# 104 chunks of edges in place of 112 in a graph network on one core

## What was changed

The edges are cut into 104 chunks of 3847. The sorted lists are padded to a multiple of 8 in place of 64, so 3848 in place of 3584. A tile then has 52 pairs, in ten units of four and four units of three; the quarters have 16, 16, 14 and 6 pairs in place of 16, 16, 16 and 8. An eviction and a stretch of row buffers is as long as its unit. Otherwise the diff replaces computed positions by `PAIR_AT` and `QUARTER_AT`.

```diff
-    C = 112
+    C = 104
     EW = -(-E // C)
     LAST = E - (C - 1) * EW
     HELD = P - 32
-    SORTED = -(-EW // 64) * 64
+    SORTED = -(-EW // 8) * 8
     J = -(-C // 2)
-    NU = -(-J // UJ)
-    JP = NU * UJ
+    NU = 2 * -(-J // (2 * UJ))
     UQ = -(-NU // NQ)
-    QC = UQ * UJ * 2
+    FULL = J - NU * (UJ - 1)
+    PAIR_AT = [u * UJ - max(u - FULL, 0) for u in range(NU + 1)]
+    QUARTER_AT = [PAIR_AT[min(q * UQ, NU)] for q in range(NQ + 1)]
...
     def pairs_of(u):
-        return range(u * UJ, min(u * UJ + UJ, J))
+        return range(PAIR_AT[u], PAIR_AT[u + 1])
...
+    def slots_of_quarter(q):
+        return slice(2 * QUARTER_AT[q] * SLOTS, 2 * QUARTER_AT[q + 1] * SLOTS)
+
+    def n_slots(q):
+        return slots_of_quarter(q).stop - slots_of_quarter(q).start
...
-            return t.rearrange("p (c x) -> p c x", x=run)[:, at // run:at // run + 2 * blocks - 1:2, :]
+            return t[:, 0:t.shape[1] // run * run].rearrange("p (c x) -> p c x", x=run)[:, at // run:at // run + 2 * blocks - 1:2, :]
...
-            rows = sb("rows", [P, ring, UJ, width], F16, scope=scope)
+            rows = sb("rows", [P, J if r == 0 else ring * UJ, width], F16, scope=scope)
...
+            def rows_of_unit(u, b):
+                at = PAIR_AT[u] if r == 0 else (u + NU * b) % ring * UJ
+                return rows[:, at:at + len(pairs_of(u)), :]
...
-                            hot = src1[q][:, (u - q * UQ) * (UJ // 2) + k // 2, :, k % 2]
-                            row = rows[:, (u + NU * b) % ring, k, :]
+                            hot = src1[q][:, (j - QUARTER_AT[q]) // 2, :, j % 2]
+                            row = rows_of_unit(u, b)[:, k, :]
...
-                        nc.scalar.activation(rows[:, (u + NU * b) % ring, 0:n, 0:2 * H], cut(ps_rows[(u + NU * b) % 4][:])[:, 0:n, :],
+                        nc.scalar.activation(rows_of_unit(u, b)[:, :, 0:2 * H], cut(ps_rows[(u + NU * b) % 4][:])[:, 0:n, :],
                                              ACT.Copy).then_inc(rows_ready, 1)
...
-                        nc.vector.tensor_scalar(dst1[q][:, 0:n * SLOTS], lanes[q][:, 0:n * SLOTS], lane_no[:, 0:1], None,
+                        nc.vector.tensor_scalar(dst1[q], lanes[q], lane_no[:, 0:1], None,
                                                 ALU.is_equal).then_inc(dst1_ready, 1)
...
-                        pairs_now = len(units) * UJ // 2
-                        nc.vector.tensor_tensor(src1[q][:, 0:pairs_now],
+                        pairs_now = (QUARTER_AT[q + 1] - QUARTER_AT[q]) // 2
+                        nc.vector.tensor_tensor(src1[q][:],
```

More of the change, by code:

```diff
@@ L146, in build @@
     J = -(-C // 2)
-    NU = -(-J // UJ)
-    JP = NU * UJ
+    NU = 2 * -(-J // (2 * UJ))
     UQ = -(-NU // NQ)
-    QC = UQ * UJ * 2
-    assert ROUNDS > 1 and P >= C >= NT and C > HELD and 0 < LAST <= EW and (P - C) * EW <= E and E % P == 0 and J == JP and NU % 2 == 0 and N * P < 1 << 22 and H == 64 and NT % 2 == 0 and NU > (NQ - 1) * UQ and UQ >= LAG and N >= P
+    FULL = J - NU * (UJ - 1)
+    PAIR_AT = [u * UJ - max(u - FULL, 0) for u in range(NU + 1)]
+    QUARTER_AT = [PAIR_AT[min(q * UQ, NU)] for q in range(NQ + 1)]
+    assert ROUNDS > 1 and P >= C >= NT and C > HELD and 0 < LAST <= EW and (P - C) * EW <= E and E % P == 0 and PAIR_AT[NU] == J and 0 <= FULL <= NU and all(at % 2 == 0 for at in QUARTER_AT) and NU % 2 == 0 and N * P < 1 << 22 and H == 64 and NT % 2 == 0 and NU > (NQ - 1) * UQ and UQ >= LAG and N >= P
     HA = H + 2
@@ L232, in build @@
         edge_sums = sb("edge_sums", [P, NT, 2])
[L235 to L241, removed]
+        src_lane = sb("src_lane", [P, NT, J], F16)
+        attr_room = sb("attr_room", [P, NT * max(J, H)])
+        attr_slot = attr_room[:, 0:NT * J].rearrange("p (s j) -> p s j", s=NT)
+        planes = sb("planes", [P, 2, SORTED + 4 * NT])
+        dst1, lanes = [[planes[:].rearrange("p v n -> p (v n)").bitcast(F16)[:, at:at + 2 * J * SLOTS][:, slots_of_quarter(q)]
+                        for q in range(NQ)] for at in (0, 2 * J * SLOTS)]
         assert 4 * J * SLOTS <= 4 * SORTED and NT * SLOTS <= 2 * J * SLOTS
@@ L799, in fetch_some_lanes @@
         def fetch_some_lanes(engine, s, r, q):
[L801 to L804, removed]
+            plain(engine.dma_start(lanes[q], lanes_dram[bass.ds(s, 1), slots_of_quarter(q)]
+                                   .broadcast_to([P, n_slots(q)]))).then_inc(lanes_in_of[r][q], 16)
         spread_scope = ctx.enter_context(ExitStack())
@@ L814, in build @@
         room = late[:].rearrange("p v n -> p (v n)")
-        assert 3 * ROOM * SLOTS + ROOM * JP // 2 <= room.shape[1] and NT * SLOTS // 2 <= 2 * SORTED
+        assert 3 * ROOM * SLOTS + ROOM * J // 2 <= room.shape[1] and NT * SLOTS // 2 <= 2 * SORTED
         apart = [room[:, b * ROOM * SLOTS:(b + 1) * ROOM * SLOTS].rearrange("p (s k) -> p s k", s=ROOM) for b in range(2)]
@@ L818, in build @@
         lanes16 = pairs.rearrange("p n v -> p (n v)")[:, 0:NT * SLOTS // 2].bitcast(F16).rearrange("p (s k) -> p s k", s=NT)
-        attr_high = room[:, 3 * ROOM * SLOTS:3 * ROOM * SLOTS + ROOM * JP // 2].bitcast(F16).rearrange("p (s j) -> p s j", s=ROOM)
+        attr_high = room[:, 3 * ROOM * SLOTS:3 * ROOM * SLOTS + ROOM * J // 2].bitcast(F16).rearrange("p (s j) -> p s j", s=ROOM)
         start_i = sb("start_i", [P, NB], I32, scope=spread_scope)
@@ L823, in build @@
                         for k in range(2)]
-        assert 2 * (LAST // SLOTS - 1) > NT and 2 * NT <= 1024
+        assert 2 * (LAST // SLOTS - 1) > NT
         check = sb("check", [P, 6], scope=spread_scope)
         over = sb("over", [6, 4], scope=spread_scope)
-        attr_two = attr_room[:].bitcast(F16)[:, 0:2 * NT * JP].rearrange("p (s j v) -> p s j v", s=NT, v=2)
+        attr_two = attr_room[:].bitcast(F16)[:, 0:2 * NT * J].rearrange("p (s j v) -> p s j v", s=NT, v=2)
         ps_src = [ps(f"ps_src{b}", [P, 512], scope=spread_scope) for b in range(2)]
@@ L1017, in sums_round @@
             rz, tn, cand = [sb(name, [P, 2, n], scope=scope) for name, n in (("rz", 2 * H), ("tn", H), ("cand", H))]
-            src1 = [sb(f"src1{q}", [P, UQ * UJ // 2, P, 2], F16, scope=scope) for q in range(NQ)]
+            src1 = [sb(f"src1{q}", [P, (QUARTER_AT[q + 1] - QUARTER_AT[q]) // 2, P, 2], F16, scope=scope) for q in range(NQ)]
             more = r + 1 < ROUNDS
@@ L1070, in put_attr @@
             def put_attr(engine, s, q):
-                units = units_of(q)
                 wait(engine, scattered, done_with(s, q))
[L1074 to L1077, removed]
+                at = slice(QUARTER_AT[q], QUARTER_AT[q + 1])
+                plain(nc.gpsimd.tensor_copy(rows[:, at, 2 * H:2 * H + 2],
+                                            attr_two[:, bass.ds(s, 1), at, :]
+                                            .rearrange("p o j v -> p (o j) v"))).then_inc(attr_put, 1)
+            def rows_of_unit(u, b):
+                at = PAIR_AT[u] if r == 0 else (u + NU * b) % ring * UJ
+                return rows[:, at:at + len(pairs_of(u)), :]
             def done_with(s, q):
@@ L1203, in gather @@
                                         ps_rows[(u + NU * b) % 4][half * SLOTS:(half + 1) * SLOTS, k * 2 * H:(k + 1) * 2 * H],
-                                        dst1[q][:, (c - q * QC) * SLOTS:(c - q * QC + 1) * SLOTS], rows_of[r % 2][:, c, :],
+                                        dst1[q][:, (c - 2 * QUARTER_AT[q]) * SLOTS:(c - 2 * QUARTER_AT[q] + 1) * SLOTS], rows_of[r % 2][:, c, :],
                                         start=True, stop=True)
@@ L1400, in one_hots @@
                     def one_hots(s, q):
-                        n = min((q + 1) * QC, 2 * J) - q * QC
                         dve.wait_ge(lanes_in[q], 16 * s + 16)
                         wait(dve, gathered, done_with(s, q))
-                        nc.vector.tensor_scalar(dst1[q][:, 0:n * SLOTS], lanes[q][:, 0:n * SLOTS], lane_no[:, 0:1], None,
+                        nc.vector.tensor_scalar(dst1[q], lanes[q], lane_no[:, 0:1], None,
                                                 ALU.is_equal).then_inc(dst1_ready, 1)
                         wait(dve, scattered, done_with(s, q))
-                        units = units_of(q)
-                        pairs_now = len(units) * UJ // 2
-                        nc.vector.tensor_tensor(src1[q][:, 0:pairs_now],
+                        pairs_now = (QUARTER_AT[q + 1] - QUARTER_AT[q]) // 2
+                        nc.vector.tensor_tensor(src1[q][:],
                                                 iota_units[:].rearrange("p (o l) k -> p o l k", o=1)
                                                 .broadcast_to([P, pairs_now, P, 2]),
-                                                src_lane[:, bass.ds(s, 1), units[0] * UJ:(units[-1] + 1) * UJ]
+                                                src_lane[:, bass.ds(s, 1), QUARTER_AT[q]:QUARTER_AT[q + 1]]
```

(4 more changed lines are left out.)

## The program it belongs to

```python
h = jnp.maximum(_layernorm(x, axis=-1), 0.0)
# in each round t, with row = src and col = dst:
m_input = jnp.concatenate([h[col], h[row], edge_attr], axis=1)
messages = m_input @ msg_W[t].T + msg_b[t]
agg = jax.ops.segment_sum(messages, row, num_segments=h.shape[0])
h = _gru_cell(agg, h, gru_Wih[t], gru_bih[t], gru_Whh[t], gru_bhh[t])
# at the end: x + h
```

## The kernel as it stood

| | |
|---|---|
| time, median of 3 runs | 2347.46 us (2345.25 to 2348.11) |
| profiled execution, its time and its span | 2346.05 us, 2344.4 us |
| mean granted TensorE clock | 0.978 |
| busy over the span: PE, DVE, ACT, POOL | 68%, 92%, 83%, 33% |
| 0 to 640 us (edges in, sort, norms): PE, DVE, ACT busy | 5.73, 585.06, 382.60 us |
| 640 to 700 us (slots taken out of the sorted lists) | 32.22, 38.95, 32.16 us |
| 800 to 1400 us (loop of the first round) | 587.27, 574.17, 578.33 us |
| DMA share in 800 to 1400 us and 1660 to 2260 us | 0.69, 0.73 |

### Profiler output for the unedited kernel

How to read it: one execution, slowest core, us unless ns; L and a number is a source line. 1 busy time by engine, 2 the same in 40 slices (tenths; PEclk the granted TensorE clock), 3 DMA queues, 4 the chain that set the end, 5 groups by cost and what they waited for, 6 DMA issues and landing times. The chain is left out here.

```text
span 2344.4 us, 126633 instructions
## 1 busy us (share of the span) xinstructions
PE 1585.9 (68%) x46870; PEld 1494.7 (64%) x46870; DVE 2148.5 (92%) x3237; ACT 1953.9 (83%) x4429; POOL 776.3 (33%) x1245
## 2 busy tenths in 40 slices
PE   0000000000057899999999999958999999999996
PEld 0000000000037799999999999948999999999996
DVE  6999999999368899999999999958999999999995
ACT  3776895564057899999999999959999999999996
POOL 1000000000464566666666666611222222222222
PEclk9999999999968999999999999979999999999998
DMA  5100000210345666667676776556677767777763
GB/s 109 40 0 0 0 0 10 69 23 22 110 104 176 210 221 232 235 237 236 236 234 230 237 234 238 200 166 218 228 246 250 245 246 246 249 246 246 247 245 118
DMA packets 176136, 400.91 MB, mean 171 GB/s; under 512 B 73500, under 2 KB 77506, under 8 KB 175572
## 3 DMA queue, kind: packets, MB, share of 16 engines
q1 hardware_dynamic: 117047, 202.53, 27.3%
q0 software_dynamic: 57296, 195.19, 24.8%
q10 hardware_dynamic: 1708, 2.10, 0.3%
HBM read 384.73 MB, written 14.67 MB: 170 GB/s over the span
## 5 line engine op out<-in xcount | busy, mean ns | idle before, releaser
L1303 ACT ACTIVATE rows<-ps_rows 128x512 f16<-128x512 f32 x2744 | 1436.2, 647 | 55.4 <-PE ps_rows L1202 47.4
L1409 DVE TENSOR_TENSOR src<-iota_units,src_lane 128x2048 f16<-128x2048 f16 (+1 forms) x784 | 861.2, 1099 | 32.1 <-PE ps_sum L1222 16.1
L1224 PE MATMUL ps_sum<-rows,src 128*64 128x132 f16 x10976 | 588.5, 222 | 11.5 <-issue 6.8
L1202 PE MATMUL ps_rows<-rows_next,planes 128*64 128x128 f16 x10976 | 558.1, 219 | 37.2 <-DVE planes L1404 23.0
L1202 PE MATMUL ps_rows<-rows_now,planes 128*64 128x128 f16 x10976 | 567.9, 219 | 20.2 <-DVE planes L1404 9.5
L1222 PE MATMUL ps_sum<-src,rows 128*64 128x128 f16 x10976 | 571.5, 221 | 5.3 <-issue 4.7
L1404 DVE TENSOR_SCALAR planes<-planes,lane_no 128x2048 f16<-128x2048 f16 (+1 forms) x784 | 532.0, 679 | 7.2 <-DMA planes<-lanes_dram 6.9
L1202 PEld LDWEIGHTS ps_rows<-rows_now,planes 128*64 128x64 f16 x10976 | 433.5, 109 | 39.8 <-ACT rows L1303 14.2
L1202 PEld LDWEIGHTS ps_rows<-rows_next,planes 128*64 128x64 f16 x10976 | 420.1, 110 | 59.5 <-DVE planes L1404 23.6
L890 PE MATMUL ps_src<-ident,late 112*64 112x112 f32 x98 | 21.2, 393 | 608.1 <-DVE late L962 588.3
L1224 PEld LDWEIGHTS ps_sum<-rows,src 128*64 128x64 f16 x10976 | 417.3, 110 | 19.5 <-issue 9.6
(11 more groups left out here) (203 smaller groups left out, 2048.1 us busy)
## 6 DMA issues: line engine op xcount, KB each, us to landing
planes<-lanes_dram POOLq DMA_DIRECT2D x294, 512.0 KB, 4.6
planes<-lanes_dram SPq DMA_DIRECT2D x291, 512.0 KB, 4.6
planes<-lanes_dram POOLq DMA_DIRECT2D x98, 256.0 KB, 4.1
planes<-lanes_dram SPq DMA_DIRECT2D x97, 256.0 KB, 4.0
rows_now<-parts_dram SPq DMA_DIRECT2D x112, 32.0 KB, 1.7
rows_next<-parts_dram SPq DMA_DIRECT2D x112, 32.0 KB, 3.8
parts_dram<-rows_now SPq DMA_DIRECT2D x1, 3136.0 KB, 16.2
sorted_dram<-planes SPq DMA_DIRECT2D x1, 3136.0 KB, 11.7
```

Of the source, the lines that this page charges most:

```text
L1202: last = nc.tensor.matmul(ps_rows[(u + NU * b) % 4][half * SLOTS:(half + 1) * SLOTS, k * 2 * H:(k + 1) * 2 * H], dst1[q][:, (c - q * QC) * ...
L1224: last = nc.tensor.matmul(ps_sum[b][at, 0:width], hot[:, at], row, start=(j == 0), stop=(j == J - 1))
L1303: nc.scalar.activation(rows[:, (u + NU * b) % ring, 0:n, 0:2 * H], cut(ps_rows[(u + NU * b) % 4][:])[:, 0:n, :], ACT.Copy).then_inc(rows_r ...
L1409: nc.vector.tensor_tensor(src1[q][:, 0:pairs_now], iota_units[:].rearrange("p (o l) k -> p o l k", o=1) .broadcast_to([P, pairs_now, P, 2] ...
```

## Measured

Run time stayed within half a per cent, down by 0.37%.

On the first chip the changed kernel took 2340.31 us (median of 10 runs) where the kernel before took 2347.78: a ratio of 0.9963, 95% interval 0.9949 to 0.9978, so about 8.7 us less by the ratio. One of the ten runs of the changed kernel was slow (2437.92 us), and the ratio leaves it out. Two later chips gave 0.9999 (0.9986 to 1.0012) and 0.9972 (0.9957 to 0.9987). The gain is small, and two large terms stand behind it.

A forecast was written before the change was run, and what follows sets the result against it. VectorE was taken to bound the sort, and TensorE, VectorE and ScalarE together the tile loops, where the engine that gains least decides. 2347 + 60 - 76 = 2331, say 2332 us, range 2306 to 2364.

The forecast's parts named there:

- 60 us more for the sort of longer lists: Sort at the start, on VectorE: more columns, 96 more small instructions and longer word-building passes add 60 us.
- 73 us less for the loops over the tiles: Tile loops: the engine that gains least saves 0.37 us a tile, times 196 tiles, so minus 73 us.
- 3 us less for small loads and transposes: Fewer window loads and narrower transposes were to give perhaps 3 us.
- The price taken for the small instructions: Sort: 96 more instructions for ends of 8 columns, at about 0.15 us each, 14 us.
- 43 us for the columns: Sort: lists of 3848 add 132 columns to each of 312 instructions at 1.04 ns a column, 43 us.
- 3 us for longer passes ahead of the sort: Ahead of the sort: longer word-building passes add about 3 us.
- The case that the forecast feared: Sort: small steps expose latency between dependent VectorE instructions, adding 75 us; loops give only 65 us: 2357 us; slower 0.27.
- the engine that gains least: Tile loops: with three engines busy 98% or more, the smallest gain decides; VectorE's, 0.34 to 0.40 us a tile.
- the 0.4 of the forecast: Tile loops, ScalarE: four of fourteen evictions lose a quarter of their columns, about 0.4 us a tile.
- where the forecast had 0.5: Tile loops, TensorE: drops 16 of some 234 matmuls a tile, about 0.5 us.

## Afterwards

### Why the prediction was right in direction and too large in size

The forecast was 2332 us, 15.5 us less than before, as a sum of three terms: 60 us more for the sort of longer lists, 73 us less for the loops over the tiles, and 3 us less for small loads and transposes. Measured were 8.7 us less on the first chip, about 6.6 less on another and nothing on a third. Both large terms were some 5 us too large, and 8 us more for the write between the stages were not in the sum.

**The main cause.** The change trades a longer stretch ahead of the loops for shorter loops, and both are nearly the same size. In three traces of each kernel the first one-hot of the loops comes at 714.7, 711.4 and 708.9 us before and at 773.3, 777.3 and 778.2 us after: 64.6 us later on the mean, and 63 us where executions are compared that begin alike (below). From there to the end the kernel before takes 1629.7, 1634.3 and 1629.4 us and the changed one 1566.5, 1560.0 and 1566.0: 67.0 us less. Runs of each part alone agree in size: with only the lists padded to 3848 the kernel took 58 us more (ratio 1.0248), with only the loops shortened, and the lists as they were, about 67 us less (0.9714; some 6 us of it seem to come from the edges that this run left out).

Ahead of the loops the 63 us are 52.6 in the sort, 8.3 in the write of the sorted lists, about 3 ahead of the sort and 1.3 in the taking of slots, less about 2.5 at the end of the sort. The direction was forecast rightly, but with these sizes only some 4 us are left of 15.5. The price taken for the small instructions, twice what they cost, offset most of the missing write; that was luck.

**The sort: the mechanism held, one price was too high.** The forecast had 43 us for the columns, 14 us for 96 more instructions on ends of 8, at 150 ns each, and 3 us for longer passes ahead of the sort. From the first min to the last the sort took 538.5 us before (59.15 to 597.68) and 591.1 after (58.62 to 649.76), so 52.6 us more. The columns cost 45 of it. The count of 96 was right, but 92 of the small instructions last 160 ns and start every 78 ns behind each other, so they cost 7 us. The case that the forecast feared, 75 us because short steps would wait for each other, did not come. The 3 us are there: without a wait for a bias the sort begins at 55.3 and 56.2 us before and at 58.6 after.

**The write of the sorted lists: a term that the forecast left out.** It took 3 us off for fewer window loads and narrower transposes and named no write. In the trace the one write of the lists to DRAM, on which all the rest waits, went from 12.6 to 20.9 us although it moved fewer bytes. Longer rows did not do it (112 rows of 30,784 bytes: 13.3 us), fewer rows did (104 rows of 28,672 bytes: 19.6 us), and the write shows 13 small packets with 104 rows against 16 with 112. Written as 96 and 8 rows it took 16.3 us, and the kernel 6.0 us less. Fewer engines, as the small packets suggest, are a part of the cause only: 8 rows an engine in place of 7 would make it 8/7 as long, but a row of the same length also took 2.0 us of an engine's time in place of 1.4, and why was not tested. This term turned a forecast saving of 3 us into a loss of about 7. The saving itself came nearly as forecast, at the end of the sort: the 112 window loads had ended after it (VectorE idle for 1.8 to 3.1 us in three traces), and in the changed kernel they end before it (0.33 us). Either half of the change does this: the idle time is 0.33 us with 104 loads and the short lists, and with 112 loads and the long ones.

On this write the Trainium skill, page "DMA: Bandwidth & Descriptors", section "Why a DMA increments its semaphore by 16 and not by 1", states that a DMA runs on the largest number of engines up to 16 that divides the slowest dimension of both sides, and that each of them ends with one write to the semaphore; by it 112 rows run on 16 engines and 104 on 13. The trace agrees with it: 16 and 13 small packets.

**The loops: near in size, wrong about which engine decides.** The forecast named VectorE as the engine that gains least, 0.34 to 0.40 us a tile, and took 0.37. The loops gained 0.32 to 0.38 us a tile, 0.34 on the mean of the traces (67.0 us over 196 tiles). But it is ScalarE that gains least. All evictions in a stretch of the second round (busy us and count), and all engines in it (PE, PEld, DVE, ACT, POOL), before (650 us long) and after (630 us long):

```profile
1650.00:2300.00 650.00, 606.21 (x1178) 1.00 0.72 246
...
1650.00:2300.00 650.00, 641.03 (x19862) 610.35 (x19863) 636.47 (x1052) 644.09 (x1430) 164.65 (x211) 1.00 0.72 246
```

```profile
1670.00:2300.00 630.00, 582.06 (x1189) 1.00 0.72 238
...
1670.00:2300.00 630.00, 614.09 (x18668) 578.65 (x18665) 608.49 (x1063) 620.56 (x1443) 134.25 (x212) 1.00 0.72 238
```

Fourteen evictions a tile make that 14 x 606.21 / 1178 = 7.20 us before and 14 x 582.06 / 1189 = 6.85 after: 0.35 us saved, not the 0.4 of the forecast. (The four shorter evictions lose a fourteenth of all columns, which would be 0.51 us if an eviction had no part that stays.) By the same stretches VectorE is busy for 0.40 us less a tile (7.56 to 7.16) and TensorE for 0.39 (7.62 to 7.23) where the forecast had 0.5. So the step that failed is the choice of the engine. That ScalarE sets the pace was shown by relieving one engine at a time in the second round: with a third of the columns taken from four of ScalarE's evictions the kernel took 2326.2 us, with about 0.3 us a tile taken from VectorE 2336.5 on the same chip, and the second round took 752 us in the first, 760 in the second and 759 to 763 in the changed kernel. With ScalarE relieved TensorE was busy for 99.3% of a stretch; no run relieved TensorE by itself. That the size of the term came out near the forecast, with another engine deciding, is luck: the three engines' gains lie between 0.35 and 0.40.

**What stays open.** The loops of one kernel differ from trace to trace by up to 7 us, and an execution may begin with 4.6 to 6 us of waiting for a bias in the preparation of the weights or with none. Six of seven traces with 104 chunks have this wait, and one of four with 112; whether the change brings it about was not tested, and if it does, it takes a good part of the net. Where executions without the wait are compared (708.9 and 711.4 us against 773.3), or with it (714.7 against 777.3 and 778.2), the first one-hot comes 63 us later. The net against 67.0 us won in the loops is smaller than the spread of the traces, and two of these six were of executions near the ends of their runs' range (the fastest of 12 of the kernel before, one of the three slowest of 12 of the changed kernel). Why one chip shows 0.4% and another nothing was not settled. The kernel before itself took 2336.45 us beside the first runs of parts and 2345.64 to 2347.07 later, on a chip of the same number, so the chip alone need not be the reason.

### What to carry to other kernels

Where a size is traded between two stages, price both with their small change, and look at the single transfers between them as well: here one write on which everything waits cost 8 us more, as much as the whole gain. The number of rows of a write can change its time more than its bytes do: count its small packets in the trace, and try another count or a split; here 112 rows were faster than 104, and 104 as 96 and 8 faster than in one. Where three engines are busy for 97% or more of a loop, work out for each what it gains before naming the one that decides. Here it was ScalarE, which kept all fourteen evictions and lost columns of four alone.

### What the runs showed of the hardware

A write of 104 rows took 19.6 to 20.9 us where one of 112 rows took 12.6 to 13.3, with rows of 28,672 or 30,784 bytes. It had 13 small packets in place of 16, and a row took 1.9 to 2.0 us of an engine's time in place of 1.3 to 1.4.

A min or max of 8 columns lasts 160 ns on VectorE, but four in a row start every 78 ns. The Trainium skill, page "VectorE: DVE Perf Modes", section "The TRN2 errata — SBUF-src ops pay a fixed extra latency per instruction", states (N+151)/0.96 ns for an fp32 add of two tensors. An estimate by it is 166 ns for 8 columns, and the trace is close to it for the length of one, with its 160 ns; the cost of one more in a row was half of that.

An eviction of 384 columns costs ScalarE about 88 ns less than one of 512: 0.35 us over the four of a tile (7.20 us for fourteen evictions of 512, so 515 ns each, and 6.85 with four of 384). With 256 columns in those four it is about 175 ns less, an estimate from 537.92 us of ScalarE for 826 evictions of 512 and 332 of 256.
